# A transformer layer on eight cores: casts in quarters, one small subtraction moved to GpSimd, another order of the first loads

**Trace summary.** The page is one execution under the profiler, slowest core; times in us unless marked ns, Lnnn a source line. Parts: engine busy times, 40 slices in busy tenths (PEclk is TensorE's granted clock), DMA queues, the critical chain, the costliest instruction groups (busy, mean ns, idle before and its releaser), DMA issues.

```text
span 1691.7 us, 29134 instructions; the slowest of 8 cores (1681.3 to 1691.7 us)
## 1 busy us (share of the span) xinstructions
PE 1618.7 (96%) x11257; PEld 745.4 (44%) x11460; DVE 984.4 (58%) x1593; ACT 712.9 (42%) x1005; POOL 334.0 (20%) x374
## 2 busy tenths in 40 slices
PE   5999989999999999989999999999999999999997
PEld 3444434444444444434444444444444444444443
DVE  3677868888898978886344435345244353443223
ACT  4555666767676666667322313213122131231111
POOL 2133434444444444445100000000000000000000
PEclk8999999999999999999999999999999999999999
DMA  9813463545545421455753523423435234332102
GB/s 220 135 44 67 78 120 76 101 108 101 114 88 107 82 52 63 138 150 188 237 137 112 124 80 108 125 75 113 112 98 126 75 125 100 100 104 71 51 12 76
DMA packets 131890, 177.20 MB, mean 105 GB/s; under 512 B 68912, under 2 KB 101808, under 8 KB 128944
## 3 DMA queue, kind: packets, MB, share of 16 engines
q1 hardware_dynamic: 126096, 135.48, 29.2%
q0 software_dynamic: 5664, 39.85, 11.7%
HBM read 132.31 MB, written 67.11 MB: 118 GB/s over the span
## 4 chain that ended last, share of the span: by engine, by line
PE 87%; DVE 6%; issue 3%; ACT 2%; DMA 1%; SPq 0%; DVEq 0%; ACTq 0%
PE ps L598 26%; PE ps L579 24%; PE ps L560 11%; PE ps L551 6%; PE ps L454 5%; PE ps L516 5%; PE ps L488 4%; PE ps L499 3%; DVE neg_sb L671 2%; PE ps L531 1%; DVE neg_sb L674 1%; DMA xe_sb<-x 1%; PE ps L477 1%; ACT pT_sb L788 1%; DMA cl_sb<-ctx 1%
## 5 line engine op out<-in xcount | busy, mean ns | idle before, releaser
L579 PE MATMUL ps<-x2T_sb,w_sb 128*128 128x512 bf16 x1912 | 421.0, 379 | 4.4 <-ACT hb_sb L826 2.3
L788 ACT ACTIVATE pT_sb<-ps 128x1024 bf16<-128x1024 f32 x320 | 327.4, 1023 | 179.7 <-PE ps L499 135.1
L867 POOL TENSOR_TENSOR pT_sb<-pT_sb,masks_sb 128x512 bf16<-128x512 bf16 (+1 forms) x320 | 307.8, 962 | 458.5 <-ACT pT_sb L788 458.4
L671 DVE TENSOR_REDUCE neg_sb<-ps 128x2 f32<-128x1024 f32 (+2 forms) x256 | 304.7, 1190 | 68.6 <-PE ps L454 68.2
L579 PEld LDWEIGHTS ps<-x2T_sb,w_sb 128*128 128x128 bf16 x1952 | 190.7, 98 | 233.4 <-ACT hb_sb L826 3.3
L598 PE MATMUL ps<-w2a_sb,hb_sb 128*128 128x512 bf16 x1006 | 225.3, 379 | 0.9
L725 DVE TENSOR_TENSOR f_sb<-ps,b_sb 128x1024 f32<-128x1024 f32 x32 | 39.2, 1225 | 299.5 <-PE ps L598 299.5
L598 PEld LDWEIGHTS ps<-w2a_sb,hb_sb 128*128 128x128 bf16 x1024 | 100.3, 98 | 120.8
L454 PE MATMUL ps<-kT_sb,qT_sb 64*128 64x128 bf16 (+3 forms) x1216 | 125.1, 280 | 18.5 <-DVE neg_sb L671 16.2
L560 PE MATMUL ps<-xnT_sb,wk_sb 128*128 128x512 bf16 (+1 forms) x518 | 131.7, 378 | 6.5 <-DVE xnT_sb L663 2.4
L551 PE MATMUL ps<-wv_sb,xnT_sb 128*128 128x512 bf16 x536 | 136.2, 380 | 0.4
(11 more groups left out here) (80 smaller groups left out, 1406.2 us busy)
## 6 DMA issues: line engine op xcount, KB each, us to landing
x_sb<-x SPq DMA_DIRECT2D x62, 512.0 KB, 4.5
ctx<-cx_sb SPq DMA_DIRECT2D x64, 256.0 KB, 2.8
cl_sb<-ctx SPq DMA_DIRECT2D x32, 512.0 KB, 4.2
x<-x_sb SPq DMA_DIRECT2D x32, 512.0 KB, 5.1
xo_sb<-x SPq DMA_DIRECT2D x32, 512.0 KB, 4.0
o<-f_sb SPq DMA_DIRECT2D x32, 512.0 KB, 2.9
w1b<-w POOLq DMA_DIRECT2D x8, 1024.0 KB, 9.5
w2b<-w POOLq DMA_DIRECT2D x8, 1024.0 KB, 9.0
```

Source lines behind the costliest of these rows:

```text
L579: mm = pe.matmul(ps_h[n % 4], w1[:, ci * 1024 + e8 * 128:ci * 1024 + e8 * 128 + 128], x2T[:, e8 * 512:e8 * 512 + 512], start=(e8 == 0), st ...
L671: v.reduce_max(nb[:, 2 * p:2 * p + 2], ps_S.rearrange("p (h k) -> p h k", h=2)[:, :, 0:n], axis=AX, negate=True)._wait_ge(s_S, pair_no(u, ...
L788: a.activation(pT[u % 2][:, 1024 * p:1024 * p + 1024], ps_T, ACT.Exp)._wait_ge(s_T, pair_no(u, p)).then_inc(s_ex, 1)
L867: g.tensor_tensor(part, part, mask, op=ALU.mult)._wait_ge(s_ex, pair_no(u, p)).then_inc(s_mk, 1)
```

**Starting point.**

| | before |
|---|---|
| time, median of 3 runs (range) | 1694.51 us (1692.96 to 1899.34) |
| profiled execution: its time / its span | 1693.29 us / 1691.7 us |
| spans of the eight cores | 1681.3 to 1691.7 us |
| busy: TensorE, VectorE, ScalarE, GpSimd | 96%, 58%, 42%, 20% |
| 0 to 50 us: TensorE, VectorE, ScalarE, GpSimd busy; DMA share | 29.17, 18.79, 20.07, 9.87 us; 0.98 |
| 50 to 100 us | 46.51, 33.82, 28.81, 13.23 us; 0.64 |
| 100 to 200 us | 94.69, 78.24, 59.31, 36.54 us; 0.30 |
| 200 to 350 us | 142.53, 121.81, 99.79, 63.40 us; 0.55 |
| 350 to 700 us | 341.95, 302.29, 235.39, 154.29 us; 0.39 |
| 700 to 715 us | 13.50, 12.29, 10.00, 6.55 us; 0.87 |
| 715 to 900 us (end of attention, start of the FFN) | 171.55, 108.67, 85.57, 50.09 us; 0.56 |
| 900 to 1690 us (FFN) | 778.80, 308.44, 174.01, 0.00 us; 0.32 |

**Reference program.**

```python
x = hidden_states                                  # 4 x 8192 x 1024, f32
n = layernorm(x)
q, k, v = (n @ Wq.T + bq) / 8, n @ Wk.T + bk, n @ Wv.T + bv     # 16 heads of 64
scores = where(abs(i - j) <= 256, q . k, -inf)
x = x + layernorm(softmax(scores) @ v)
h = relu(layernorm(x) @ W1 + b1)                   # 1024 -> 4096
x = x + layernorm(h @ W2 + b2)                     # 4096 -> 1024
```

**Modification.** The 16 casts in DRAM, a piece of 128 x 4096 each, become 64 casts of a quarter each, three or so slots apart. The low part of the maximum is made by a GpSimd `tensor_tensor` instead of a VectorE `scalar_tensor_tensor`, and stands in GpSimd's order ahead of the mask of the same slot. In the prelude the statistics are taken one tile at a time between the other steps, GpSimd waits for x tiles 4 to 7 ahead of the second and third pieces of the key and query weights, and x tiles 8 and 9 are loaded once tiles 2 and 3 have been normalised.

```diff
@@ -78,21 +78,22 @@
 BATCH_OF = {t: n for n, (t0, m) in enumerate(BATCHES) for t in range(t0, t0 + m)}
 
 
-def norm(n):
-    t0, m = BATCHES[n]
-    tiles = range(t0, t0 + m)
-    return ([(kind, t) for t in tiles for kind in ("l0", "l1")] + [("rs", n), ("nm", n)] +
-            [(kind, t) for t in tiles for kind in ("ap", "tr")])
-
-
 def turned(n):
     t0, m = BATCHES[n]
     return [("pt", t, half) for t in range(t0, t0 + m) for half in range(2)]
 
 
 def prelude():
-    return (norm(0) + turned(0) + norm(1) + kq(0, 0) + kq(0, 1) + turned(1) + norm(2) +
-            kq(0, 2) + turned(2) + kq(1, 0) + kq(1, 1))
+    def stats(t):
+        return [("l0", t), ("l1", t)]
+
+    def apply(n):
+        t0, m = BATCHES[n]
+        return [("rs", n), ("nm", n)] + [(kind, t) for t in range(t0, t0 + m) for kind in ("ap", "tr")]
+
+    return (stats(2) + stats(3) + apply(0) + stats(4) + turned(0) + kq(0, 0) +
+            stats(5) + apply(1) + stats(6) + kq(0, 1) + turned(1) +
+            stats(7) + apply(2) + kq(0, 2) + turned(2) + kq(1, 0) + kq(1, 1))
 
 
 PREP = ("a0", "a1", "am", "ax", "b0", "b1", "bn", "st")
@@ -148,7 +149,8 @@
         for i, step in enumerate(PREP):
             extra[s0 + 4 + (3 * i + 1) // 2].append((step, 0, k))
     for i in range(16):
-        extra[50 + 11 * i].append(("cast", i % 2 + 1, i // 2))
+        for quarter in range(4):
+            extra[50 + 11 * i + 3 * quarter - quarter // 3].append(("cast", i % 2 + 1, i // 2, quarter))
     extra[311].append(("ld", 1, 0))
     for s, piece in ((270, 6), (273, 7), (288, 4), (290, 5), (292, 0), (294, 2), (308, 1), (309, 3)):
         extra[s].append(("w1", piece))
@@ -679,8 +681,6 @@
                     view = mh[u % 2][:].rearrange("p (q h c) -> p q h c", q=4, h=2)
                     both = nb[:, 16:24].rearrange("p (q h) -> p q h", h=2)
                     v.tensor_copy(view[:, :, :, 0], both)._wait_ge(s_neg, u + 1).then_inc(s_mh, 1)
-                    v.scalar_tensor_tensor(view[:, :, :, 1], both, 1.0, view[:, :, :, 0], op0=ALU.mult,
-                                           op1=ALU.subtract)._wait_ge(s_mh, 2 * u + 1).then_inc(s_mh, 1)
             elif kind == "PV" and it[2] % 4 == 3:
                 u, hd = it[1], it[2] // 4
                 n = 2 * u + hd
@@ -842,12 +842,10 @@
             g.dma_start(wv[:, 4096 * c:4096 * c + 4096], wv_d[c, :, :]).then_inc(s_wv[c], 16)
 
         load_kq(0)
-        for i in range(2, 4):
-            g.wait_ge(s_x[i], 16)
+        for i in range(4):
+            g.wait_ge(s_xe[i], 16)
         load_kq(1)
         load_kq(2)
-        for i in range(4):
-            g.wait_ge(s_xe[i], 16)
         load_v(0)
         load_kq(3)
         load_kq(4)
@@ -859,6 +857,12 @@
                    ("q", 6, 7), ("q", 7, 7)]
         w2_free = {0: 59, 2: 59, 1: 63, 3: 63}
         for it in order:
+            if it[0] == "S" and it[2] == 4:
+                u = it[1]
+                both = neg[:, 24 * (u % 2) + 16:24 * (u % 2) + 24].rearrange("p (q h) -> p q h", h=2)
+                view = mh[u % 2][:].rearrange("p (q h c) -> p q h c", q=4, h=2)
+                g.tensor_tensor(view[:, :, :, 1], both, view[:, :, :, 0], op=ALU.subtract)._wait_ge(
+                    s_mh, 2 * u + 1).then_inc(s_mh, 1)
             if it[0] == "T":
                 u, p = it[1], it[2]
                 a, b, m = MASKED[p]
@@ -868,19 +872,20 @@
             elif it[0] == "cast":
                 k = it[2]
                 src, dst, done = (w1_d, w1b_d, s_c1) if it[1] == 1 else (w2_d, w2b_d, s_c2)
-                g.dma_start(dst[k, :, :], src[k, :, :]).then_inc(done[k], 16)
+                cols = slice(1024 * it[3], 1024 * it[3] + 1024)
+                g.dma_start(dst[k, :, cols], src[k, :, cols]).then_inc(done[k], 16)
             elif it[0] == "w1":
                 k = it[1]
-                g.wait_ge(s_c1[k], 16)
+                g.wait_ge(s_c1[k], 64)
                 g.wait_ge(s_pj, filled[w1_free[k]])
                 g.dma_start(w1[:, 4096 * k:4096 * k + 4096], w1b_d[k, :, :]).then_inc(s_w1[k], 16)
             elif it[0] == "w2l":
                 k = it[1]
-                g.wait_ge(s_c2[k], 16)
+                g.wait_ge(s_c2[k], 64)
                 g.wait_ge(s_T, pair_no(w2_free[k], 4))
                 g.dma_start(w2a[:, 4096 * k:4096 * k + 4096], w2b_d[k, :, :]).then_inc(s_w2[k], 16)
         for k in range(4, 8):
-            g.wait_ge(s_c2[k], 16)
+            g.wait_ge(s_c2[k], 64)
         g.wait_ge(s_PV, 8 * NU)
         g.dma_start(w2a[:, 16384:20480], w2b_d[4, :, :]).then_inc(s_w2[4], 16)
         g.dma_start(w2b[:, 0:4096], w2b_d[6, :, :]).then_inc(s_w2[6], 16)
@@ -897,7 +902,7 @@
             load_x(t)
         for dst, src in ((bk, bk_d), (bq, bq_d), (ident, ident_d), (masks, masks_d), (b1, b1_d)):
             sp.dma_start(dst[:], src[:, :]).then_inc(s_const, 16)
-        for t in range(4, 10):
+        for t in range(4, 8):
             load_x(t)
 
         def load(s, k):
@@ -940,6 +945,7 @@
                         xn[i][:])._wait_ge(s_ap, t - 1).then_inc(s_xt[g % 3][i], 16)
                 if t < 4:
                     sp.wait_ge(s_ap, t - 1)
+                    load_x(t + 6)
                     load_x(t + 8)
                 elif t == 7:
                     sp.dma_start(bv[:], bv_d[:, :]).then_inc(s_bv, 16)
```

**Predicted.** The prediction took TensorE, busy for 96% of the span, to bound the kernel. From 1694.5 us it took 5 us for the start and 10 us for the low part, giving 1679.5 us; forecast 1680 us, range 1667 to 1690.

**After the run.** Run time stayed within half a per cent, down by 0.3%.

| | before | after |
|---|---|---|
| time, median of 6 runs | 1693.3 us | 1687.24 us |
| ratio to before, 95% interval | | 0.997 [0.996, 0.9981] |
| profiled execution: time / span | 1693.29 / 1691.7 us | 1686.34 / 1684.8 us |
| spans of the eight cores | 1681.3 to 1691.7 us | 1681.8 to 1684.8 us |
| TensorE busy in 0 to 50 us | 29.17 us | 21.50 us |

The kernel became 0.3% faster, about 5 to 6 us: under half of the 15 us that the sum gave, though inside the range, near its upper end.

The account below looks back on a forecast made before the run.

Parts of the forecast that it names:

- The start: In the prelude, early x tiles land near 14 us instead of 24.04 us; projections keep part of that, gaining 5 us.
- The low part: In attention, on GpSimd ahead of the mask, it removes two thirds of TensorE's 15.1 us waits for maxima: 10 us.
- The casts: Casts in quarters: no TensorE wait names them; 48 more issues cost 26 us of mostly waiting GpSimd; counted 0.
- The rival: In attention, in-order GpSimd makes the low part 0.6 us late in 64 units: 38 us lost against 15 won, 1718 us.

**Why the prediction was wrong.**

The forecast was 1680 us: 5 us from the start, 10 us from the low part, nothing from the casts. The kernel took 1687.24 us against 1693.3 us. The direction and "within 2%" held; the size did not. The main cause is that the second and third pieces of the key and query weights were held back behind the early x tiles, which cost 8.8 us.

**The start: this step failed.** The prediction had it that with the later tiles and the second and third weight pieces out of the way the early x tiles would land near 14 us, and counted a gain of 5 us. The new start cost 5.2 us instead (with the whole start as before, casts and low part kept, the kernel took 1681.86 us). Two things were wrong in it. The tiles landed late all the same: GpSimd, which waits for the last of them, goes on at 20.32 us instead of 24.04 us. The DMA rate shows why 14 us was out of reach. These are stretches of the changed kernel's slowest core; the last column is GB/s, the one before it the share of the DMA engines' time:

```profile
0.00:10.00 10.00, 0.00 (x0) 0.00 (x0) 3.97 (x10) 1.28 (x1) 1.41 (x6) 1.00 0.78 143
10.00:20.00 10.00, 3.41 (x24) 2.77 (x25) 4.59 (x11) 4.16 (x7) 0.00 (x0) 1.00 1.00 302
```

As an estimate, 143 GB/s for 10 us and 302 GB/s for 4 us are 2.6 MB, and the first six tiles alone, 512 KB each, are 3.1 MB; besides, the next four tiles are issued into the same engines at 12.54 us. Worse, the prediction counted what comes earlier by the new order and not what comes later by it. The second weight piece is issued at 20.32 us instead of 8.03 us, and TensorE waits 7.02 us for it, until 29.05 us, with tiles ready that it can't multiply. That is the main cause of the shortfall: with nothing but GpSimd's first waits put back, so that this piece is issued at 8.65 us, the changed kernel took 1678.46 us, 8.8 us less. The rest of the new start, the order of the statistics and the later loads of x8 and x9, gains about 3.6 us, a size known only to about 4 us. That is not the forecast's mechanism either: with x8 and x9 out of the way and the weights as before, the early tiles let GpSimd go on at 24.99 us, no earlier than before the change. Only holding back the weights brought them forward, to 20.32 us, and that cost more than it gave.

**The low part: the mechanism right, the size within its interval, the place half seen.** The prediction said that the tiny operation takes about 1 us on VectorE because a mask multiply holds GpSimd, and that moving it gives 10 us. Moved alone, in the kernel before, it gave 7.6 us [4.6 to 10.5]. The trace of before has both cases: 1.06 us beside a mask of 1.16 us, begun 0.15 us after the mask and ended 0.05 us after it, and 0.20 us at 234.87 us, where no mask ran. Over its eight cores 54 of the 512 low parts took 0.20 us, and the others about 1.06 us. The Trainium skill (SBUF — State Buffer, Who interferes with whom) states that a VectorE instruction with two SBUF inputs contends with a GpSimd instruction that reads SBUF, and that of two that contend the one that comes second is blocked until the other has finished; the trace agrees, 1.06 against 0.20 us. The waits for the maxima, from which the 10 us were taken as two thirds of 15.1 us, fell by 4.6 us, to 10.5 us in the changed kernel. VectorE got its microsecond back in nearly every one of the 64 units of attention, but TensorE did not: from unit 15 to 51 a unit became 0.06 us shorter, about 2 us in all, and 6.5 us came between unit 51 and the end of attention, where the layernorm ahead of the FFN shares VectorE, up to 1.1 us in a unit.

**The casts: a missed gain of 2.9 us.** The prediction counted 0, since no wait of TensorE names them. But one wait named nothing: at 233 us TensorE stood still for 4.86 us on the slowest core, with no releaser in the profile ("issue"). With the casts in quarters alone the unit of attention in which it lay took 11.5 us on every core, against 11.5 to 18.6 us with whole casts, and the kernel 1688.95 us, 0.17% less than the kernel before, or 2.9 us [1.2 to 4.7].

**The rival.** The strongest way to the other side was that GpSimd, in order behind masks and cast issues, makes the low part too late for the transpose of the maximum. It did not come: the 48 added issues, at 0.56 us, are 26.9 us of GpSimd and the 64 low parts 15.9 us, and still that transpose is in no line of TensorE's waits; in a unit near 409 us the low part is ready 1.56 us ahead of it.

The balance in per cent of 1693.1 us: low part 0.45 and casts 0.17 gained, 0.61 together as measured; the weights held back 0.52 lost, the rest of the start 0.21 gained; left are 0.30, the 0.3% measured. The last two terms are differences of measured ratios, so that the whole must come out; what checks itself is 0.45 and 0.17 against 0.61.

**What to carry to other kernels.**

Before a load is put behind another, look up who waits for each and when: bringing one operand forward is worth nothing when its partner is the one moved back, and at this start, where the DMA share is 0.78 to 1.00, the x tiles came 3.7 us earlier and the weights were issued 12.3 us later. When an instruction of a few elements takes as long as its large neighbour on another engine and ends with it, move it or order it ahead of the neighbour; look for its worth where its engine is fullest, not in the mean of the span. A wait without a releaser that strikes some cores and not others can be a term of the sum too: compare one mark for each stage over all cores, and the stage that differs names the suspect.

**What the runs showed of the hardware.**

A tiny VectorE operation can take as long as the GpSimd operation beside it: the low part took 1.06 us beside a mask of 1.16 us and 0.20 us alone, and on GpSimd 0.23 us ahead of the mask.

TensorE can stand still for 3 to 5 us with no releaser that the profile shows: 4.86 us at 233 us in the kernel before, 3.30 us until 718 us with the casts alone, 4.38 us until 712.9 us with the start put back. On the core and at the time of the first, a packet of 16,384 bytes on the instruction queue, begun at 233.59 us, took 2.95 us, where those of the other seven cores about then took 0.90 to 1.40 us; ahead of the second, one begun at 706.5 us took 6.96 us, and ahead of the third, one begun at 703.0 us took 6.34 us. This fits late code behind large transfers, but it is not shown, and not every case fits: with the low part alone core 1 stood still for 3.09 us until 235.56 us, and its packet of that size, begun at 232.2 us, took 0.90 us; with the start put back one of 4.02 us, begun at 511.4 us on core 3, was followed by no such stall. The Trainium skill (Runtime: NRT & Kernel Launch, Instruction fetch mechanics) says that engines refill their instruction memory in 16 KiB blocks through a DMA queue of their own, and that the cost is mostly hidden; the size of the packets agrees, and whether these stalls are that cost no run here shows.

After such a stall TensorE ran slower for a while: in the kernel before, the two matmuls with ones that took 0.38 us at 228 us took 0.61 us at 238 us and 0.64 us at 241.7 us, and 0.38 us again at 244.8 us. The granted clock there was 0.50 from 238 to 242 us, the level of 1.2 GHz, and 1.00 again from 244 us; TensorE had stood still for 4.86 us ahead of it. With the casts alone it was 0.50 from 718 to 722 us, behind the stall of 3.30 us, and 1.00 from 724 us. So such a stall costs more than its own length: the unit with 4.86 us took 18.6 us instead of 11.5 us.
